# Expert tiles begun on an early list, routing spread over slots, packed expert numbers and early tail loads

**Profiler page.** The page is one execution under the profiler, slowest core; times in us unless marked ns, Lnnn a source line. Parts: engine busy times, 40 slices in busy tenths (PEclk is TensorE's granted clock), DMA queues, the critical chain, the costliest instruction groups (busy, mean ns, idle before and its releaser), DMA issues. The chain is left out here.

```text
span 2393.8 us, 43204 instructions
## 1 busy us (share of the span) xinstructions
PE 1858.2 (78%) x11618; PEld 1251.0 (52%) x11619; DVE 1300.5 (54%) x3764; ACT 1090.3 (46%) x3565; POOL 992.9 (41%) x1395
## 2 busy tenths in 40 slices
PE   4664888888896888888896888888888887367670
PEld 3543555555533555555534656665666665356660
DVE  4775666666433666666433455556556555344435
ACT  2442556656532666566523444544545453122220
POOL 0001444544201444444403766666666665122234
PEclk8776999999997999999997999999999998688885
DMA  2006990000000000000001000000000000111113
GB/s 103 26 26 80 124 112 0 0 0 0 5 0 10 1 1 0 0 0 0 1 0 75 1 6 6 9 6 6 9 6 6 7 8 10 27 36 34 33 35 105
DMA packets 73592, 54.77 MB, mean 23 GB/s; under 512 B 6640, under 2 KB 69488, under 8 KB 72944
## 3 DMA queue, kind: packets, MB, share of 16 engines
q1 hardware_dynamic: 69104, 44.38, 11.2%
q0 software_dynamic: 4352, 8.95, 1.2%
HBM read 42.27 MB, written 28.48 MB: 30 GB/s over the span
## 5 line engine op out<-in xcount | busy, mean ns | idle before, releaser
L551 POOL TENSOR_TENSOR b_rot<-b_k_unit,b_tables 128x512 f32<-128x512 f32 x64 | 81.7, 1276 | 381.7 <-DVE b_k_unit L916 242.5
L630 PE MATMUL banks<-ident,b_rot 128*128 128x128 f32 x1024 | 148.7, 293 | 64.0 <-DVE b_rot L921 37.4
L806 ACT ACTIVATE b_prob<-banks,b_neg,b_q_scale 128x128 f32<-128x128 f32 x256 | 115.7, 452 | 121.0 <-DVE b_neg L952 121.0
L630 PEld LDWEIGHTS banks<-ident,b_rot 128*128 128x128 f32 x1024 | 118.2, 149 | 95.6 <-issue 55.2
L1959 POOL DMA_INDIRECT expert_answers<-d_y,d_x_row x72 | 69.1, 959 | 224.7 <-ACT d_y L1824 224.0
L1510 DVE TENSOR_REDUCE c_neg<-banks 128x1 f32<-128x128 f32 x256 | 72.4, 283 | 146.3 <-PE banks L1240 130.4
L1271 PE MATMUL banks<-c_prob_t,c_v 128*64 128x256 f32 (+1 forms) x1024 | 116.8, 350 | 32.8 <-issue 32.8
L1150 POOL TENSOR_SCALAR c_prob<-c_prob,c_inv_sum 128x128 f32<-128x128 f32 x128 | 77.4, 605 | 153.8 <-DVE c_inv_sum L1516 153.3
L621 PE MATMUL banks<-b_wqkv,b_h 128*128 x256 | 126.7, 619 | 14.7 <-POOL b_h L546 8.2
L1521 DVE COPY c_prob_t<-banks 128x384 f32<-128x384 f32 x128 | 70.5, 551 | 113.5 <-PE banks L1258 113.0
L808 ACT ACTIVATE b_prob<-banks,b_neg,b_q_scale 128x192 f32<-128x192 f32 x256 | 128.8, 503 | 0.0
(11 more groups left out here) (316 smaller groups left out, 5386.2 us busy)
## 6 DMA issues: line engine op xcount, KB each, us to landing
expert_rows<-in_pad SPq DMA_DIRECT2D x8, 2064.0 KB, 45.1
d_x_row<-expert_rows SPq DMA_DIRECT2D x72, 64.5 KB, 1.8
d_w<-in_d_w SPq DMA_DIRECT2D x2, 2048.0 KB, 10.5
d_back<-expert_answers SPq DMA_DIRECT2D x16, 256.0 KB, 3.5
x_fea<-in_x_fea SPq DMA_DIRECT2D x16, 128.0 KB, 2.2
x_tok<-in_x SPq DMA_DIRECT2D x16, 128.0 KB, 2.2
out_x<-d_res SPq DMA_DIRECT2D x8, 256.0 KB, 2.4
b_wqkv<-in_b_wqkv SPq DMA_DIRECT2D x1, 1536.0 KB, 8.4
```

The source lines that it names most:

```text
L551: nc.gpsimd.tensor_tensor(by_head(rot_k[j][:, 0, :]), by_head(k_unit[:, :]), table(l, 2, j), ALU.mult)
L630: last = mm(bank(b)[:, c * P:(c + 1) * P], src[:, w, c * P:(c + 1) * P], M.ident[:, :], is_transpose=True, start=(w == 0), stop=(w == 1))
L806: a(own_p[:, k, 0:P], bank(b)[:, 0:P], ACT.Exp, bias=own_n[:, k, 0:1], scale=q_scale[u][:, 0, 2 * p + k:2 * p + k + 1], accum_out=own_s[:, ...
```

**Old kernel.**

| | before |
|---|---|
| time, median of 3 | 2397.05 us |
| profiled execution | 2395.64 us, span 2393.8 us |
| TensorE busy, granted clock | 1858.2 us (78%), 0.913 of full speed |
| VectorE, ScalarE, GpSimd busy | 1300.5, 1090.3, 992.9 us |
| TensorE busy in 1900 to 2000 us (attention) | 89.98 us of 100, clock 0.98 |
| TensorE busy in 2000 to 2100 us (drain, lists, first tiles) | 47.13 us of 100, clock 0.68 |
| TensorE busy in 2100 to 2200 us (expert tiles) | 69.71 us of 100, clock 0.90 |
| TensorE busy in 2350 us to the end (tail) | 0 us of 44 |

**Task.**

```python
probs = softmax(xf @ Wr)                         # xf: 4096 tokens x 128, 8 experts
topk_probs, topk_experts = top_k(probs, 2)
cap = 1280
for e in range(8):
    gate = sum(where(topk_experts == e, topk_probs, 0))
    vals, idx = top_k(where(has, gate, -inf), cap)     # the 1280 largest gates
    h = relu(xf[idx] @ W1[e]) @ W2[e]                  # 128 -> 512 -> 128
    y = y.at[idx].add(g[:, None] * h)
x = layernorm(x + y)
```

**Patch.** The rows of early sequences are put in place while the last sequence is scored, and from the full tiles that they make, up to 40 tiles are listed in its slots. The expert stage starts on those. The places of sequence 14 and the whole routing of sequence 15 move into it, spread over its first 12 tiles, where the remaining 32 tiles are listed too. In the attention, the choices of a sequence are made in slots 1 to 4 (four operations in each) and its places in slots 5 and 6; its rows are sent in two halves, from two sets of buffers. In the drain the output projection is taken in parts.

The threshold search has 30 steps, from tile 12 on: all of VectorE's work for a step stands in even tiles, TensorE's sum behind odd tiles. Eight expert numbers are packed into one integer, read once for each group. There are eight answer buffers in place of four. In the tail all eight blocks are loaded at once into buffers of their own, ScalarE weighs the first answer and normalises, GpSimd adds the residual.

```diff
-            def choose(s):
+            def choose(s, part):
...
+                own_p.k = 1 + 4 * part
+                if part == 0:
+                    dve.wait_ge(S["r_exp"], C + s + 1)
+                    probabilities(v, own_p, M)
+                if part == 1:
+                    first_choice(v, own_p, M, s)
...
-                if p == 1 and older:
-                    choose(s - 2)
-                if p == 2 and older:
+                if 1 <= p <= 4 and older:
+                    choose(s - 2, p - 1)
+                if p == 5 and older:
                     dve.wait_ge(S["b_made"], C + g - 1)
-                    locate(s - 2)
+                    locate_ranks(s - 2)
+                if p == 6 and older:
+                    locate(s - 2, u)
+                if last:
+                    early_lists(p)
...
+    for n in range(16):
+        tile(n, n % 8, n // 8, n // 2 - 6, n)
+    with eng.Fori(0, EARLY // 8 - 2) as i:
         for q in range(8):
-            tile(8 * i + 8 + q, q, 4 * i + 4 + q // 2, None)
+            tile(8 * i + 16 + q, q, i + 2, 4 * i + 2 + q // 2, None)
+    middle()
...
             def tile(n, q, j, k, at):        # TensorE
-                if q == 0:
-                    for ahead in range(-2, 8):
-                        if exists(at, -ahead):
-                            which[ahead] = pe.value_load(expert_of[0:1, bass.ds(n + ahead, 1)], min_val=0, max_val=EXPERTS - 1)
                 if coming(at, 1):
                     turn_x(n + 1, (q + 1) % 8)
-                if k is not None and q % 2 == 1:
-                    count_step(k)
+                if q == 0:
+                    which["packed"] = pe.value_load(M.packed[0:1, bass.ds(j, 1)], min_val=0, max_val=(1 << 30) - 1)
                 up(n, q)
                 if exists(at, 1):
                     turn_h(n - 1, q - 1)
                 if exists(at, 2):
-                    down(n - 2, q - 2)
+                    down(n - 2, q - 2, expert(q - 2))
+                if at == 4:
+                    pe.wait_ge(S["chosen"], 1)
+                    pe.wait_ge(S["place_14"], 1)
+                    rank(S["ranked_15"])
+                if searching(at) and q % 2 == 1:
+                    count_step(k)
...
+            def expert(q):
+                return bass.ds((which["packed"] >> (3 * (q + 2))) & 7, 1)
...
             def tile(n, q, j, k, at):        # VectorE
                 if coming(at, 1):
                     low(n + 1, q + 1)
                 if exists(at, 1):
                     take_turned(n - 1, q - 1)
-                if k is not None:
-                    search(k, q % 2)
+                if at is not None and at < 12:
+                    late_lists(at)
+                if q % 2 == 0 and exists(at, 14):
+                    raise_threshold(k - 1)
+                if q % 2 == 0 and searching(at):
+                    count_gates(k)
...
             def tile(n, q, j, k, at):        # GpSimd
+                if at == 0:
+                    pool.wait_ge(S["place_14"], 1)
+                    send_rows(0, 0)
+                    send_rows(0, 1)
+                if at == 1:
+                    pool.wait_ge(M.sent, 64 * (SEQ - 2))
+                    keep_rows(nc.gpsimd, M, LAST, 1).then_inc(S["row_ready"], 1)
...
-            bring(0)
-            bring(1)
+            for b in range(NBLK):
+                sp.dma_start(back[b][:, :, :, :], answers[b, :, :, :, :]).then_inc(came[b], 16)
             for b in range(NBLK):
                 sp.wait_ge(S["res_ready"], b + 1)
                 sp.dma_start(out_v[b, :, :, :], res[b % 2][:, :, :]).then_inc(stored[b % 2], 16)
-                if b + 2 < NBLK:
-                    bring(b + 2)
...
+            def scale(b):                     # ScalarE, tail
+                act.wait_ge(came[b], 16)
...
+                    last = a(part[b % 2][:, t, :], back[b][:, 0, t, :], ACT.Copy, scale=kept[0][:, b * TB + t:b * TB + t + 1])
...
+            def normalise(b):
+                act.wait_ge(S["shift_ready"], b + 1)
...
+                    last = a(res[b % 2][:, t, :], total[b % 2][:, t, :], ACT.Identity, bias=shifted[b % 2][:, t:t + 1], scale=rstd[b % 2][:, t:t + 1])
```

More of the change, by code:

```diff
@@ L1039, in over_head_pairs, with per_tile, per_expert, keep_rows @@
     drain(SEQ - 1, 1)
+def per_tile(ap, width=EXPERTS):
+    return ap.unsqueeze(2).broadcast_to(list(ap.shape) + [width])
+def per_expert(ap, tiles=TILES):
+    return ap.unsqueeze(1).broadcast_to([P, tiles, EXPERTS])
+def keep_rows(eng, M, s, u):
+    for k in range(2):
+        eng.tensor_copy(M.row[u][k][:, :, DIM].bitcast(I32), M.ids[:, k, bass.ts(s, TILES)])
+        last = eng.tensor_copy(M.row[u][k][:, :, 0:DIM], M.x3[:, :, :])
+    return last
+def rank_rows(mm, M, place):
+    mm(place[:, 0:2 * EXPERTS], M.before_b[:, :], M.r_mask[:, :, :].rearrange("p j e -> p (j e)"), start=True, stop=False, skip_group_check=True)
+    mm(place[:, EXPERTS:2 * EXPERTS], M.ones_b[:, :], M.r_mask[:, 0, :], start=False, stop=True, skip_group_check=True)
+    mm(place[:, 2 * EXPERTS:], M.ones_b[:, :], M.r_mask[:, 0, :], start=True, stop=False, skip_group_check=True)
+    return mm(place[:, 2 * EXPERTS:], M.ones_b[:, :], M.r_mask[:, 1, :], start=False, stop=True, skip_group_check=True)
@@ new lines, in second_choice, with gate_weights @@
+def second_choice(v, own, M, s):
+    first, second = (m[:, bass.ts(s, TILES), :] for m in (M.first, M.second))
+    own.link(v.tensor_reduce(M.r_col[6], M.r_a[:, :, :], AX, ALU.max))
+    own.link(v.tensor_tensor(second, M.r_a[:, :, :], per_tile(M.r_col[6]), ALU.is_equal))
+    own.link(v.tensor_tensor(M.r_a[:, :, :], first, second, ALU.add))
+    return v.tensor_copy(M.r_mask[:, :, :], M.r_a[:, :, :])
+def gate_weights(v, M, s):
+    return v.tensor_tensor(M.gate_w[:, bass.ts(s, TILES), :], M.r_prob[:, :, :], M.r_a[:, :, :], ALU.mult)
@@ new lines, in add_ranks, with places @@
+def add_ranks(v, own, M, ranked):
+    own.link(v.tensor_tensor(M.r_at[:, :, :], ranked[:, 0:2 * EXPERTS].rearrange("p (j e) -> p j e", j=TILES), per_expert(M.filled[:, :]), ALU.add))
+    own.link(v.tensor_tensor(M.filled[:, :], M.filled[:, :], ranked[:, 2 * EXPERTS:], ALU.add))
+def places(v, own, M, s, u):
+    for k, (mask, tmp) in enumerate(((M.first, M.r_prob), (M.second, M.r_at))):
+        own.link(v.tensor_tensor(tmp[:, :, :], M.r_at[:, :, :], mask[:, bass.ts(s, TILES), :], ALU.mult))
+        own.link(v.tensor_reduce(M.r_place[:, k, :], tmp[:, :, :], AX, ALU.add))
+    return v.tensor_copy(M.place[u][:, :, :], M.r_place[:, :, :])
@@ new lines, in full_tiles, with tiles_left @@
+def full_tiles(v, own, M):
+    own.link(v.tensor_copy(M.ends_i, M.filled[:, :]))
+    own.link(v.tensor_single_scalar(M.ends_i, M.ends_i, 7, ALU.logical_shift_right))
+    own.link(v.tensor_copy(M.ends, M.ends_i))
+    own.link(v.tensor_tensor(M.tiles, M.ends, M.region_tile, ALU.subtract))
+def tiles_left(v, own, M):
+    own.link(v.tensor_scalar(M.ends, M.filled[:, :], float(P - 1), None, ALU.add))
+    own.link(v.tensor_copy(M.ends_i, M.ends))
+    own.link(v.tensor_single_scalar(M.ends_i, M.ends_i, 7, ALU.logical_shift_right))
+    own.link(v.tensor_copy(M.ends, M.ends_i))
+    own.link(v.tensor_tensor(M.tiles, M.ends, M.region_tile, ALU.subtract))
+    own.link(v.tensor_tensor(M.tiles, M.tiles, M.used, ALU.subtract))
@@ new lines, in pack_lists @@
+def pack_lists(v, own, M, at, n):
+    k, m = at // 8, n // 8
+    by_8 = M.list_e[:, at:at + n].rearrange("p (k q) -> p k q", q=8)
+    own.link(v.tensor_tensor(by_8, by_8, M.octal.unsqueeze(1).broadcast_to([P, m, 8]), ALU.mult))
+    own.link(v.tensor_reduce(M.pack_f[:, k + 1:k + 1 + m], by_8, AX, ALU.add))
+    own.done(v.tensor_copy(M.pack_i[:, k + 1:k + 1 + m], M.pack_f[:, k + 1:k + 1 + m]))
+    own.link(v.tensor_scalar(M.pack_high[:, k:k + m], M.pack_f[:, k + 1:k + 1 + m], 64.0, None, ALU.mult))
+    own.link(v.tensor_single_scalar(M.pack_low[:, k:k + m], M.pack_i[:, k:k + m], 18, ALU.logical_shift_right))
+    own.link(v.tensor_tensor(M.packed[:, k:k + m], M.pack_high[:, k:k + m], M.pack_low[:, k:k + m], ALU.bitwise_or))
@@ L1069, in causal_attention @@
         r = sb("c_r", [P, TILES, DIM])
[L1070 to L1077, removed]
         RANK = PW
-        x3 = M.b_w1[:, PW:PW + TOK].rearrange("p (j c) -> p j c", j=TILES)
+        x3 = M.x3
         x3_fea = M.center[:, :, :].rearrange("p a c -> p (a c)")
@@ L1123, in keep_x2, with store, send @@
                 nc.gpsimd.tensor_copy(M.xb[:, 1, bass.ts(s, TOK)], x2[u][:, :, :].rearrange("p j c -> p (j c)")).then_inc(S["x2_kept"], 1)
-            def store(s, older):
+            def store(s, u, older):
                 pool.wait_ge(S["x3_ready"], C + s + 1)
                 if older:
-                    pool.wait_ge(M.sent, 64 * s)
+                    pool.wait_ge(M.sent, 64 * (s - 1) + 32)
                 gate(pool, S["spare"])
[L1130 to L1133, removed]
+                keep_rows(nc.gpsimd, M, s, u).then_inc(S["row_ready"], 1)
```

(184 more changed lines are left out.)

307 lines of the change are left out of this document (148 added, 159 removed).

**Forecast.** The prediction took the kernel as one chain of stages, TensorE carrying the work but often idle in the last three; turn 30, expert tiles 75, tail 25 and attention 18 us sum to 148 off 2397: 2249 us, range 2208 to 2292.

**Outcome.** Change in run time: -5.3%.

The changed kernel takes 2269.7 us (median of 4 runs, 2267.93 to 2271.65) against 2395.57 us for the kernel before (median of 4 runs, one more than in the section on the time before): a ratio of 0.9472, 95% interval 0.9461 to 0.9484, or 125.9 us less. The profiled execution has a span of 2267.1 us, 126.7 us less than the 2393.8 us of before.

| stage | before, us | after, us | difference |
|---|---|---|---|
| up to the attention's first inverse | 1296.3 | 1297.4 | +1.1 |
| causal attention, to its last inverse | 708.2 | 722.2 | +14.0 |
| turn: to the first tile's copy | 63.2 | 25.1 | -38.1 |
| the 72 expert tiles, first to last copy | 261.1 | 169.9 | -91.2 |
| tail | 64.9 | 52.5 | -12.4 |

What follows compares the result with a forecast made beforehand.

Steps and rivals of the forecast that it cites:

- the expert tiles: Expert stage, 72 tiles: 190 us forecast where 265.6 us stood, about 75 us less.
- two causes: Expert tiles: one load in place of ten leaves 1 to 1.5 us a group; search behind the up-projection, 2.5 us a tile.
- The turn to the experts: Between attention and first expert tile: full list, last places and scatter no longer stand ahead; first tile 30 us earlier.
- The tail: Last eight blocks: all loads ahead and normalisation on ScalarE, 25 us in place of 50, 25 us less.
- the 3.1 us for a block: Tail: expected time of each block, 25 us for eight in place of 50.
- The attention: Causal attention: spreading the lump of sixteen linked choice operations saves about 1.3 us for each of 14 sequences, 18 us.
- The rival, shifts and masks: Expert tiles: unpacking repeated for every matmul holds TensorE's sequencer 2.5 us more a tile, 180 us, about 2430 us; slower 0.03.
- the four parts: Forecast savings: turn to the experts 30 us, expert tiles 75 us, tail 25 us, attention 18 us.

**Why the prediction held in the sum and failed in two of its parts.**

**The main cause: the expert tiles, 91.2 us of the 126.7 us by which the profiled span shrank.** I had said 75 us, from two causes, and both hold. Putting ten register loads back at each group's head in the changed kernel took 2337.5 us, 67.8 us more than the 2269.7 us of the change: a head then takes 10.9 us in place of 3.2, with 7.3 us in which TensorE waits for nothing that the profile shows, and its next products run 0.63 us instead of 0.39. Putting the threshold search back ahead of the up-projection took 2304.8 us, 35.1 us more: TensorE waits 29 times about 1 us for VectorE's counts, and a pair of tiles takes 5.9 us instead of 4.5. Between the first and the last tile the ten loads cost 62.1 us and the search 35.1 us, 97.2 us together; no run put both back at once. That is 6 us more than the stage gained, and most of it is the size of what was put back: the eight heads with ten loads take 84.5 us against 81.5 us before, and a pair with the search put back 5.88 us against 5.71, 5 us over 30 pairs. A third cause, which I had not counted, works the other way: the search has 30 steps where it had 32, and a step lengthened a pair by 1.45 us before (5.71 less twice 2.13), so two fewer are worth 2.9 us, an estimate. The changed stage also has a stall of its own, two steps of 4.5 and 3.2 us around tile 12, about 3 us more than two usual ones: the scatter of the last sequence's rows keeps GpSimd busy, the answers behind it leave late, and TensorE waits 1.50 us for a row. I had taken 2.5 us a tile and 1.3 us more at a head; a searching tile takes 2.25 us (4.51 us a pair), and a head 1.2 us more.

**The turn to the experts: right, a little low.** I said 30 us, from taking the full list, the last places and the scatter off the way to the first tile. The timelines give 38.1 us (63.2 to 25.1 us). I had not counted two parts of it. The drain behind the attention, from its last inverse to TensorE's last routing product, is 7.6 us shorter (21.2 to 13.6 us), and some 5 us belong to the packed expert numbers: with ten register loads back this stage took 30.2 us in place of 25.1. That leaves some 25 us for what I did count, read from the two traces; no run isolated it.

**The tail: right direction, half the size.** I said that with all loads ahead a block would take 3.1 us, and 25 us would go; it takes 4.66 us, and 12.4 us went. The loads no longer pace it, as forecast. The step that failed was the 3.1 us for a block, for which I had no row and in which no engine waits for another. ScalarE's work for one block alone lasts 3.2 us in the changed kernel, and 1.43 us of waiting for VectorE come on top. With two buffers, the sum of a block waits until ScalarE has normalised the second block before it, and that normalisation waits for the statistics of the block in between: VectorE and ScalarE take turns. With a third buffer for the sums the pitch fell to 3.67 us and the tail from 52.5 to 46.5 us. The kernel then took 2264.5 us against 2269.7 us; the intervals of the two ratios overlap, so it is the pitch that shows the cause.

**The attention: wrong sign.** I said that spreading the sixteen linked operations of the choices, one lump on VectorE before, would save 1.3 us a sequence, 18 us; the stage got 14.0 us longer, 12.9 us of it in the thirteen sequences from the third to the last but one (596.2 to 609.1 us). I looked at the lump and not at where the change put GpSimd's scatter. Its second half moved to the last slot of a sequence, behind the store (GpSimd's copies of a sequence's rows) and ahead of z, the sum that the next sequence needs first. TensorE waits 4.2 us for that sum where it waited 1.7 us, and the clock granted to it falls from 0.96 to 0.94 of full speed between 1400 and 1800 us. Three runs show it. With the spread undone, the scatter put back to the middle of the sequence with it, the kernel took 2258.8 us, 10.9 us less, and the thirteen sequences 596.7 us, as before. With the spread kept and only the sum z moved ahead of store and scatter it took 2204.8 us, 64.9 us less, the wait was 0.4 us and the clock 1.00. With the sum ahead and the lump back it took 2242.6 us, so the spread of choices, places and scatter is worth 37.8 us, 2.7 us for each of 14 sequences where I had said 1.3 without a row for it, and the place of the scatter ahead of z hid that. What it saves is idle time of TensorE ahead of the weighing of the values, 30.5 us with the lump against 4.9 us without it over 500 us: VectorE's copy of the probabilities stood behind the lump. Where the lump stays and only the store stands ahead of z, moving z is worth 16.2 us (2258.8 to 2242.6 us), which leaves some 49 us of the 64.9 us for the scatter in between, an estimate, since the two pairs of runs differ in the lump too.

The scatter can't simply go to another engine's queue: the Trainium skill, "GPSIMD Engine Reference", section "8. Key points", says that indirect transfers are GpSimd's only. In every trace here they are issued there, mostly at 0.95 to 1.05 us each; no run tried another engine.

**The clock** makes that wait dearer than it looks. In the changed kernel the granted clock was 1.00 up to one such wait and 0.50 in the 4 us behind it, the lower of its two levels (1.2 GHz of 2.4), and 1.00 again some microseconds later. The Trainium skill, "TensorE: Matmul & The Clock Gate", section "HAM oscillation — how this bites in real kernels", describes a loop whose wait in every round lets the clock fall, so that each round starts slowly; there the wait is for a transfer, here for GpSimd's sum. The traces agree: between 1400 and 1800 us the mean granted clock is 0.94 with the wait and 1.00 without it.

**The rival, shifts and masks that hold TensorE's sequencer for 2.5 us a tile, did not come.** Most tiles without search take 2.13 or 2.14 us in the changed kernel, as in the one before, and a searching pair takes 4.51 us with shifts and masks against 4.45 us with ten loads in their place.

Of the four parts two came out better than I said (8 and 16 us) and two worse (13 and 32 us). That the sum of 148 us lay near the measured 126 us owes something to these errors standing against each other, which is luck.

**What to carry to other kernels.**

Register loads on TensorE's sequencer stood in the open here, 7.3 us of idle time for ten: pack what a group needs into one word, and let one load bring it. When work is spread over slots, follow the in-order queue of every engine that gets a part, and ask which operation behind it somebody waits for first; here one sum that stood behind a store and a scatter cost 64.9 us and turned a gain of 37.8 us into a loss of 10.9 us. And where two engines hand a pair of buffers to and fro, follow the chain round the buffers; here it set the pitch, 4.66 us, and not the 3.2 us of ScalarE's own work.

**What the runs showed of the hardware that I had not expected.**

A register load at a group's head costs TensorE about 0.86 us, an estimate: nine more of them lengthen a head from 3.2 to 10.9 us. That figure holds the slower products behind the gap as well; of the idle time alone, 7.3 us for ten loads, it is 0.73 us each.

A wait of 4.2 us once in a sequence cost more than itself. Without it the twelve sequences that had it are 63.9 us shorter, 5.3 us each, though only 3.8 us of waiting went each time (4.2 to 0.4 us). The rest lies behind the wait. These are rows of windows of the changed kernel ahead of one such wait, in it, right behind it and a slot later (columns: window, length, busy us and instructions of TensorE, its weight loads, VectorE, ScalarE, GpSimd; granted clock; DMA share; GB/s):

```profile
1842.00:1845.00 3.00, 2.97 (x26) 1.97 (x25) 0.55 (x4) 0.00 (x0) 2.59 (x4) 1.00 0.05 16
1846.00:1850.00 4.00, 0.00 (x0) 0.00 (x0) 1.94 (x6) 2.47 (x11) 3.51 (x6) 0.96 0.10 35
1850.00:1854.00 4.00, 3.87 (x18) 2.76 (x18) 1.06 (x4) 0.32 (x2) 2.84 (x4) 0.50 0.00 0
1857.00:1860.00 3.00, 3.00 (x28) 2.06 (x26) 2.44 (x8) 1.65 (x9) 2.03 (x3) 1.00 0.00 0
```

TensorE does nothing in the 4 us of the wait, GpSimd is busy for 3.51 of them, and the next 4 us hold 18 products at half the clock, where 3 us at the full clock hold 26 or 28.
